# One program order for four engines, or an order for each of them

**Profiler page.** The page is one execution under the profiler, slowest core; times in us unless marked ns, Lnnn a source line. Parts: engine busy times, 40 slices in busy tenths (PEclk is TensorE's granted clock), DMA queues, the critical chain, the costliest instruction groups (busy, mean ns, idle before and its releaser), DMA issues.

```text
span 1122.0 us, 26713 instructions
## 1 busy us (share of the span) xinstructions
PE 1029.5 (92%) x10760; PEld 787.7 (70%) x10760; DVE 897.9 (80%) x2153; ACT 641.2 (57%) x1196; POOL 349.1 (31%) x399
## 2 busy tenths in 40 slices
PE   6868799999999999989999999999999997889994
PEld 5457465578868775578878775578868775767773
DVE  2984527989889968999889868999889866879983
ACT  2412226667565456668565456668575556566763
POOL 1970001233232311233332311233233222435550
PEclk8979989989999999999999999989999999889997
DMA  8000010000000010000000010000000000000000
GB/s 317 0 1 1 0 38 1 1 2 2 2 2 1 5 45 2 1 2 2 1 2 12 1 48 1 1 1 2 1 2 12 1 20 11 2 1 11 3 2 19
DMA packets 15830, 16.35 MB, mean 15 GB/s; under 512 B 2013, under 2 KB 14301, under 8 KB 15325
## 3 DMA queue, kind: packets, MB, share of 16 engines
q1 hardware_dynamic: 15709, 14.66, 4.4%
HBM read 10.46 MB, written 2.10 MB: 11 GB/s over the span
## 4 chain that ended last, share of the span: by engine, by line
PE 60%; DVE 29%; issue 4%; ACT 4%; POOL 1%; DMA 0%; DVEq 0%; POOLq 0%; ACTq 0%; SPq 0%
PE ps L510 8%; PE ps L563 4%; PE ps L503 3%; PE ps L585 3%; PE ps L569 3%; PE ps L557 3%; PE ps L546 3%; PE ps L430 3%; PE ps L418 3%; PE ps L462 3%; PE ps L492 3%; DVE tiles L886 2%; PE ps L484 2%; DVE feats L923 2%; PE ps L485 2%
## 5 line engine op out<-in xcount | busy, mean ns | idle before, releaser
L1245 POOL TENSOR_TENSOR gbase<-zhat,gamma 128x512 f32<-128x512 f32 x64 | 82.4, 1287 | 380.0 <-DVE scl L1041 372.4
L1253 POOL TENSOR_TENSOR zq_sqq<-zq_sqq,qinv 128x512 f32<-128x512 f32 x64 | 67.9, 1063 | 269.7 <-DVE qinv L1065 269.7
L563 PEld LDWEIGHTS ps<-grad,k_sc 64*65 64x65 f32 x2048 | 68.8, 141 | 32.7 <-issue 27.6
L722 ACT COPY w_sb<-ps 65x1024 f32<-65x1024 f32 x72 | 72.4, 1005 | 32.1 <-PE ps L563 30.8
L563 PE MATMUL ps<-grad,k_sc 64*65 64x64 f32 x2048 | 77.5, 227 | 8.7 <-DVE grad L1059 8.7
L510 PEld LDWEIGHTS ps<-w_sb,keys 65*64 65x64 f32 x2048 | 66.6, 140 | 21.2 <-issue 14.6
L510 PE MATMUL ps<-w_sb,keys 65*64 65x64 f32 x2048 | 74.5, 227 | 3.8 <-ACT w_sb L722 1.8
L510 PE MATMUL ps<-w_sb,queries 65*64 65x64 f32 x2048 | 73.6, 225 | 4.5 <-DVE zhat L1040 1.8
L510 PEld LDWEIGHTS ps<-w_sb,queries 65*64 65x64 f32 x2048 | 65.6, 139 | 15.0 <-issue 7.1
L1248 POOL TENSOR_TENSOR k_sc<-k_tok,scl 128x512 f32<-128x512 f32 x64 | 75.7, 1183 | 0.0
L546 PE MATMUL ps<-pack_ttt,h 128*128 128x512 f32 x128 | 71.2, 645 | 3.4 <-DVE zhat L1040 2.8
(11 more groups left out here) (238 smaller groups left out, 2601.6 us busy)
## 6 DMA issues: line engine op xcount, KB each, us to landing
x<-in_x SPq DMA_DIRECT2D x8, 256.0 KB, 3.0
xc<-x SPq DMA_DIRECT2D x16, 128.0 KB, 2.4
out_x<-xc SPq DMA_DIRECT2D x16, 128.0 KB, 2.5
pack_ttt<-in_ttt SPq DMA_DIRECT2D x1, 1216.0 KB
w_sb<-in_compose SPq DMA_DIRECT2D x1, 1024.0 KB, 6.9
keys<-in_gam_bet_rows SPq DMA_DIRECT2D x1, 1024.0 KB
pack_attn<-in_attn SPq DMA_DIRECT2D x1, 864.0 KB, 10.5
pack_expert<-in_expert SPq DMA_DIRECT2D x1, 792.0 KB, 12.0
```

The lines of the kernel that those rows point to most:

```text
L563: last = mm(bank[2 * f + c][0:C, h * HD:(h + 1) * HD], k_sc[64 * c:64 * c + 64, HH * f + h, :], grad[64 * c:64 * c + 64, h, :], start=Fals ...
L722: nc.scalar.copy(w_sb[:, f, :, :, :].rearrange("p b h d -> p (b h d)"), ps[0:C, 2 * f:2 * f + 2, :].rearrange("p a c -> p (a c)")).then_in ...
L1245: P.tensor_tensor(gbase[:, cols], zhat[:, cols], gamma2[:, cols], ALU.mult).then_inc(S["g_hat"], 1)
L1253: P.tensor_tensor(heads(zq_hat[:, cols]), heads(zq_hat[:, cols]), per_head(qinv[:, hs]), ALU.mult).then_inc(S["zq_ready"], 1)
```

**Starting point.**

| | before |
|---|---|
| median of 3 runs | 1125.43 us (1123.97 to 1129.13) |
| time of the profiled execution | 1123.78 us |
| span of its profile | 1122.0 us |
| mean granted TensorE clock | 0.955 |
| TensorE matmul busy | 1029.5 us (92%) |
| TensorE weight load busy (overlaps) | 787.7 us (70%) |
| VectorE busy | 897.9 us (80%) |
| ScalarE busy | 641.2 us (57%) |
| GpSimd busy | 349.1 us (31%) |
| chain that ended last | TensorE 60%, VectorE 29%, issue 4%, ScalarE 4%, GpSimd 1% |

**Computes.**

```python
sa, ca, ga, sb, cb, gb = mod(c0)              # silu(c) @ wmod, six rows per sequence
h = layernorm(x) * (1 + ca) + sa              # layer 0
# attention by random features (16 heads of 8, 32 features), then LN, FF 128-512-128, LN
x = x + ga * performer_block(h)
h = layernorm(x) * (1 + cb) + sb
x = x + gb * moe_top1(h)                      # 8 experts: shared FF 128-512-128 + low-rank part of the expert

h = layernorm(x) * (1 + ca1) + sa1            # layer 1: 16 heads of 64, chunks of K = 64 tokens
def step(carry, chunk):                       # serial over the 8 chunks of a sequence
    W, b = carry
    Z1 = xk @ W + b;  x_hat = (Z1 - mean) / std
    gxh = (g * x_hat + be - (xv - xk)) * g
    grad = (HD*gxh - gxh.sum() - x_hat*(gxh*x_hat).sum()) / (HD*std)
    W, b = W - einsum(eta * xk, grad), b - (eta * grad).sum()
    Zq = xq @ W + b
    return (W, b), xq + g * norm(Zq) + be
x = x + ga1 * (scan(step, h) @ wo)
h = layernorm(x) * (1 + cb1) + sb1
x = x + gb1 * sigmoid(mix_r(h) @ Wr) * (relu(mix_k(h) @ Wk)**2 @ Wv)   # mixes with the token before
```

**Change tried.** The three strings that all engines shared are replaced by three strings for each of the four engines. The strings of an engine hold only the tokens in which that engine has work. All else is as before.

```diff
--- before.py
+++ after.py
@@ -103,9 +103,26 @@
 
 
 
-FIRST_ORDER = "1010111010010110100101100101010111010100001010"
-ROUND_ORDER = "rk1k0ls10navqsnzbcql0avzk0kbdlc1aedvz1wleb1wavqkyzcy0lfbcqdfkalevzdwnybeav0zokck01flbdq0qcwaeyvz1dqfblwo11kncayvze10dbqk1lfec1wy0wlyadvz1bf0ea0vkzoqwq1cly0bdckffeaqvzobdlkw10cavzlewbyyd0cavmz0bfdekqkl0fcqeawwvyzy1dofk0lfmq10eaw0vzb0qlcyd1mbo1ewcqya1vz0bcfdn1defwyewy1offm0o1m"
-LAST_ORDER = "rkmslmavzbkclsavzkqbdqclkaevlzwydbaevwzkcbkcldqyfaevzmwqdlfbkayvzceoqbfldcwklavymzbecfdkqavzwelbdocqkwayvzlmdqfybaevwzfykceblodfkcwavqydzlbfeawvykqzcqbckledofawyvzqebldfwqceayvkzmbdwqcolfeyawkvdmzybfelwofcayvzqbcdfqemwoydewmyffmommmmm"
+ORDERS = {
+    "PE": (("1010111010101010010101101010100110011100100010"),
+        ("snr0kskl01a1qnblq0ak0nkldb1ead1leb1akq0bfdlqkeafdl0baek0lokd1bfq0qea0q1bfldo11knea1bdkl1qfel10ab1df0ea0oqk0lq1"
+          "bdfkfeaolqdbk10alebd0amf00dbekqkflqea1dofk0mlq0fea0b011bqmd1ol1enfaqd0b1defe1of0fmo1m"),
+        ("mrkslsakblmkabqldqekaldmbakqekbldfqaeldbfaeokqblkdflambdeqkfaebdklqoaflmdbqaekfebkldolaqfdbefaqkqeblkdoafedqbf"
+          "lqkmealobdfqeamkbdlfeaobfmdqqfodeemffmommmmm")),
+    "ACT": (("1010111011010110100010110010011011100100001010"),
+        ("srkn01lk0a1vqsnlq0avkkld1aevw1dle01awkvq0dflqkaevnfdlawvek0lko1f0q1dwqea10vqflwdo1k1n1aev0kdwlqfel1a0vf0wd1aev"
+          "w0oqklq1dkffae0ovlwqdk10alved0mawvdf0ekqkflwaewqv0dofk1m0lqfe0aw01v01qnd1ol1eawfdvq10dmfewewoff10mo1m"),
+        ("rmkslakvsmlkavlqdqekavldwakvqelkmdfwqaevldwfavokeqlkdflawvmdeqkfavewdklqaomvwfldqavekwfeldkowalvqdfeafvqkqelwk"
+          "daofvwedqfwlqmkeavlwodfqeakvmdwlfeawofvfdqqodmewewmffommmmmm")),
+    "DVE": (("0110111100100110100101110010011110000010110010"),
+        ("0rn101nazbc0az0bc1aez1yeb1azcy0bcaze0banzyc0e1b0cyaez1b11caez10by1c01yaze1by01a10ezcy0bca0n0zeybcazebcmayz0bce"
+          "0eyamyz0110eazyb1cmb01ce1na0zy0bce0y1eym11m"),
+        ("rmmazbcazbcazeybazcebcaeyzmbmayzcbceayzbcaezyebcazmybazecebycayzbazecbyceayzembyceazmybcazeybecyazbcmeymeymmmm"
+          "mm")),
+    "POOL": ((""),
+        ("zzzyyzzyzoyzzyoyzyoyzozyzzyyyzoyzyzyyooo"),
+        ("zzzyzyzyzzyzoyzyzyyzoozyoyzyzyzyyzooyyoo")),
+}
 PER_TOKEN = {"v": SLOTS, "z": SLOTS, "w": SLOTS, "y": SLOTS, "0": N_STEPS, "1": N_STEPS, "r": 1, "s": 2, "k": SLOTS, "l": SLOTS, "a": SLOTS, "b": SLOTS, "c": SLOTS, "d": SLOTS,
              "q": SLOTS, "e": SLOTS, "f": SLOTS, "o": NJ, "m": 2 * N_MIX}
 
@@ -115,15 +132,16 @@
 }
 
 
-def turns():
-
+def turns(engine):
+
+    first, middle, last = ORDERS[engine]
     taken = dict.fromkeys(PER_TOKEN, 0)
-    for what in FIRST_ORDER + ROUND_ORDER.replace("n", "") + (PAIRS - 2) * ROUND_ORDER.replace("n", "m") + LAST_ORDER:
+    for what in first + middle.replace("n", "") + (PAIRS - 2) * middle.replace("n", "m") + last:
         pair, step = divmod(taken[what], PER_TOKEN[what])
         taken[what] += 1
         if pair < PAIRS:
             yield what, pair, step
-    assert all(taken[what] >= PAIRS * n for what, n in PER_TOKEN.items()), taken
+    assert all(n in (0, PAIRS * PER_TOKEN[what]) for what, n in taken.items()), taken
 
 
 PER_BATCH = [f"ln{n}_{what}" for n in range(1, 6) for what in ("var", "std", "hat")]
@@ -611,7 +629,7 @@
                         last = mm(bank[b][:, t * D:(t + 1) * D], kact[:, t * 128:(t + 1) * 128], w_vf[:, :], start=True, stop=True)
                     end(last, b)
 
-            for what, p, step in turns():
+            for what, p, step in turns("PE"):
                 if what in "01":
                     layer0(p, step, int(what))
                 elif what == "r":
@@ -801,7 +819,7 @@
                     src = filled(act, f"r_{n}")
                     nc.scalar.activation(r_sb, src, ACT.Sigmoid).then_inc(drained(f"r_{n}"), 1)
 
-            for what, p, step in turns():
+            for what, p, step in turns("ACT"):
                 if what in "01":
                     layer0(p, step, int(what))
                 elif what == "r":
@@ -1112,7 +1130,7 @@
                     V.tensor_tensor(xh, xh, o3, ALU.add).then_inc(S["x_final"], 1)
 
             steps[0] = 0
-            for what, p, step in turns():
+            for what, p, step in turns("DVE"):
                 if what in "01":
                     layer0(p, step, int(what))
                 elif what == "r":
@@ -1265,7 +1283,7 @@
                 to = xc_pair[:, p % 2, j, :]
                 P.tensor_tensor(to, to, at, ALU.add).then_inc(S["x_ttt"], 1)
 
-            for what, p, step in turns():
+            for what, p, step in turns("POOL"):
                 if what in "zy":
                     slot(what, p, step)
                 elif what == "o":
```

**Outcome.** The edit saved 1.5% of the run time.

The kernel takes 1107.03 us (median of 4 runs, 1101.94 to 1112.22), against 1124.7 us before (4 runs); the ratio is 0.9846, with a 95% interval of 0.9809 to 0.9883. The profiled execution took 1109.01 us with a span of 1107.2 us.

What follows compares the result with a forecast made beforehand. TensorE was taken as the bound, busy for 1029.5 of 1122.0 us. Gains of 17 us (middle), 4 us (opening) and 2 us (end) sum to -23 us; 4 us given back leaves -19 us: 1106 us, range 1086 to 1131 us.

Steps and rivals of the forecast that it cites:

- What bounds it: Whole kernel: TensorE bounds it, busy for 1029.5 of 1122.0 us; the change can only win its idle time and the clock.
- The middle: Long middle, layer 0 of one pair overlapping layer 1 of the pair before: own orders fill about half the waits, 17 us.
- The waits named: In the middle: transposes of a normalized tile behind VectorE, 7.2 us in 10 waits; state update behind the gradient, 5.7 in 4.
- The opening: Before 170 us: two chains of dependent stages with nothing else to fill, loads first; 4 us of 34.2 us idle time won.
- The end: Behind 980 us: the last mixing stages are one chain, with waits of 5.0 and 3.4 us; 2 us won.
- The clock, left as it was: In the middle: the granted clock of 0.97 was left unchanged, with no term in the sum.
- The other side: Banks' ring blocked by another draining order: 1160 us if waits double the middle's 34.6 us idle, 1143 at half; slower: 0.16.
- moved tokens meeting a busy VectorE: Taken off the sum of -23 us: some gain is given back where a moved token meets a busy VectorE, 4 us.

**Why the total was right and its split was not.**

The kernel went from 1124.7 to 1107.0 us (ratio 0.9846). The main cause is that the engines' own sequences, taken together, leave TensorE less time without work and let it run its matmuls more often at the higher clock. The profiles share their 14.8 us out as 8.0 us of idle time (92.5 to 84.5) and 6.8 us of matmul time. Single executions agree on the first part: two of the kernel before with a mean granted clock of 0.958 took 1119.4 and 1120.1 us, one of the kernel after with 0.959 took 1112.2 us, so 7 to 8 us at nearly the same clock. The rest of the 17.7 us, some 10 us, goes with the clock, which was 0.947 to 0.958 in 27 executions of the kernel before and 0.959 to 0.970 in the four of the kernel after. Why the clock rose isn't settled.

**What bounds it: right.** TensorE was taken as the bound, and only its idle time and its clock could change. The same 10760 matmuls ran, and the gain is the sum of those two.

**The middle, "about half" of 34.6 us of small waits, 17 us: wrong, and the largest term.** Cut at bounds that move with the work, idle time there fell from 34.6 to 31.2 us only. The waits named did fall (transposes behind a norm from 7.2 us to 1.3 us, the state update behind the gradient from 5.7 to 2.8 us), but others came in their place (3.6 us for ScalarE's keys, 1.3 us before), so one wait's fall was no measure of the sum.

**The opening, 4 us of 34.2 us: the mechanism right, the size too small.** Idle time there fell by 5.3 us, and the stretch was 6.8 us shorter; with the new sequences in the opening alone it was 8.0 us shorter, 157.3 against 165.3 us. The opening was thought to have nothing else to fill; it has two sequences to interleave, and VectorE's place ahead of TensorE counts there. Two of VectorE's 46 tokens of the opening, the second norm of both sequences, set one place later again, made it 9.2 us longer, and TensorE's wait for the normalized tiles there grew from 4.3 to 10.4 us. Together with five norms set later in a round, which left the three rounds as long as they were (752.9 against 752.3 us), the kernel took 1117.7 us instead of 1107.0. With the same TensorE sequence in the opening but the other engines following it, the opening took 181.6 us.

**The end, 2 us of idle time: wrong.** Idle time there was 23.7 us before and 24.4 us after, with the two waits of 5.0 and 3.4 us unchanged. Layer 1 of the last pair as a whole was still 2.9 us shorter, as the matmuls took 163.6 instead of 166.6 us at a granted clock of 0.93 instead of 0.91.

**The clock, left as it was: wrong; this step hid the others' errors.** A mean of 0.955 over 1122.0 us, at two levels of 1.2 and 2.4 GHz, is 101 us at the lower level; 0.964 over 1107.2 us is 80 us. The unchanged kernel shows the price: among its executions beside the experiments, those with a clock of 0.947 took 1129.0 to 1130.7 us, those with 0.956 took 1121.8 to 1123.1 us, so some 7 us for 0.009, which is the rise in the profiles. The Trainium skill (TensorE: Matmul & The Clock Gate, Terms) puts the penalty at about the throttled time times the share of the clock that is withheld; from the 21 us less at the lower level that is an estimate of 10 us. The trace has 6.8 us of matmul time less; part of the throttled time may have been time in which TensorE had no matmul, which wasn't measured.

Total idle time doesn't set the clock. With some of VectorE's norms of layer 0 later (two in the opening, five in a round), the kernel had 95.8 us of idle time, more than the 92.5 us before the change, and a clock of 0.964 to 0.972 in 11 executions. Nor does a stage's own string set it: the old end took 199.3 us at 0.91 in the kernel before, and 194.7 us at 0.93 where VectorE took norms of layer 0 earlier, which leaves the end's strings as they were; idle time was 32.7 us in both. So the end's gain of 2.9 us can't be put down to its new string by one profile, and which moves raise the clock isn't known. The Trainium skill (TensorE: Matmul & The Clock Gate, HAM oscillation — how this bites in real kernels) says that idle gaps of TensorE bring the lower clock. The traces agree where many gaps came at once: with all engines on TensorE's sequence the opening had 44.0 us of idle time at 0.89, against 28.2 us at 0.93 with each engine on its own.

**The other side, a ring of banks blocked by an engine that drains in another order, 1143 to 1160 us: not this outcome.** A slowdown of that size did come in another kernel, for the most part by another way. With the old sequences everywhere and VectorE alone taking its norms of layer 0 one place earlier, the kernel took 1143.3 us, 2.1% more than before. Of the 19.9 us by which its rounds grew, 5.1 us were idle time and 14.8 us matmul time at a lower clock. A new wait for a bank that ScalarE drains took 3.9 us, so the ring was the smaller part; the prediction had no price for the clock.

So the forecast of -19 us lay near the measured -17.7 us by luck, because errors cancelled. The middle's waits were put some 14 us and the end's almost 3 us too high, the opening 1 us too low; against that stood 4 us that were taken off for moved tokens meeting a busy VectorE, 7 us from the clock that weren't counted, and some 3 us by which the timed executions gained more than the profiled one.

What stays open: with the new sequences in one stage alone, the ratios were 0.9915 (opening), 0.9918 (rounds) and 0.9946 (end), gains that sum to 2.2%, where the whole gave 1.5%, a difference hardly beyond the intervals. In the profiles the idle time adds up, -7.9 us in the three kernels together and -8.0 us in the whole; the matmul time doesn't, -17.6 us against -6.8 us. So the idle time won can be shared out among the stages, and what the clock gave can't. Nor is it shown that one shared order couldn't do as well: the only new one that ran, TensorE's, took 1305.4 us, and it wasn't fitted to the other engines.

**What to carry to other kernels.**

Where engines with streams of their own are interleaved by hand, one common order ties each engine's position to that of the busiest one; letting them differ can pay even where the busiest is at 92%, but a sequence has to fit the others': a few norms moved by a place or so in VectorE's alone cost 1 to 2% here. Look for the engine that must be ahead of TensorE (here VectorE's norm before a transpose), and cut profiles by work, not by time, so that idle time and the price of the clock can be read apart. Where the same strings ran, a stage's idle time came back within 2 us; its matmul time differed by up to 7 us at the same idle time (722.3 and 729.5 us in the new rounds), so read the clock from many executions and not from one profile. Treat it as a term of the sum wherever TensorE's work is moved.

**What the runs showed that was not expected.**

VectorE's busy time in the rounds fell from 651.0 to 638.6 us with the same 1582 instructions. Of that, 6.8 us are the second norm (13.9 to 7.1 us in the rounds). The shift of the keys' features grew over the whole kernel, but in the opening (5.1 to 13.0 us); in the rounds it kept its time (21.0 and 21.7 us). The groups over the whole span (busy us, mean ns of one), first the kernel before, then the kernel after:

```profile
L943 DVE TENSOR_TENSOR feats<-feats,kmax 128x512 f32<-128x512 f32 x32 | 26.1, 874 | 0.3
L886 DVE TENSOR_SCALAR tiles<-y,mv,inv 128x128 f32<-128x128 f32 x32 | 16.1, 562 | 0.3
```

```profile
L961 DVE TENSOR_TENSOR feats<-feats,kmax 128x512 f32<-128x512 f32 x32 | 34.7, 1142 | 0.3
L904 DVE TENSOR_SCALAR tiles<-y,mv,inv 128x128 f32<-128x128 f32 x32 | 9.3, 354 | 0.3
```

The second norm went from 562 to 354 ns an instruction and the shift of the keys' features from 874 to 1142 ns, at the same shapes, with nothing but the order changed. The single instructions in the traces tell what ran beside the slow ones: GpSimd. In the kernel before, the 17 of the 32 norm instructions that overlapped no GpSimd instruction took 333 to 347 ns, the 15 that overlapped one took 474 to 1298 ns. In the kernel after, 23 overlapped none (335 to 347 ns), and 9 did (340 to 479 ns). The shift of the keys' features took 676 to 693 ns wherever it overlapped none, and up to 2840 ns where it did. So a new order also sets how often the two meet. That GpSimd is the cause is read from this overlap alone, as no run moved GpSimd's instructions by themselves.
